# TensorE's order within a head pair: mask products in front of the value products

### What does this kernel compute?

```python
shift = silu(t) @ W_ada.T + b_ada
h = _ln(x, ln1_g, ln1_b) + shift
qkv = (h @ Wqkv.T).reshape(b, n, 3, H, HD)
q = _ln(qkv[:, :, 0].transpose(0, 2, 1, 3), qn_g, qn_b)
k = _ln(qkv[:, :, 1].transpose(0, 2, 1, 3), kn_g, kn_b)
v = qkv[:, :, 2].transpose(0, 2, 1, 3)
scores = einsum('bhnd,bhmd->bhnm', q, k) / sqrt(HD)
attn = softmax(scores, axis=-1)
o = einsum('bhnm,bhmd->bhnd', attn, v)
x = x + o.transpose(0, 2, 1, 3).reshape(b, n, H * HD) @ Wout.T
...   # gate, top-k tokens of each of 8 experts, their two layers, added back
```

### What was edited?

The mask products and two of their three waits move from in front of the score products to in front of the value products, directly behind the first chunk. The wait for `lo_ready` stays in front of the score products. Number, shape and operands of all products stay the same.

```diff
+                    if cur:
+                        need(prob_ready, u)
+                        need(max_ready, u + 1)
+                        par = hp % 2
+                        for hh in range(2):
+                            both = sc[:, hh * TT * N:(hh + 1) * TT * N].rearrange("p (j i n) -> p j i n", j=TT, i=TT)
+                            for it in range(TT):
+                                nc.tensor.matmul(both[:, :, it, :], m[par][:, hh * TT + it:hh * TT + it + 1].to_broadcast([P, P]),
+                                                 neg_ident[:, :].rearrange("p (o n) -> p o n", o=1).to_broadcast([P, TT, P]),
+                                                 start=(it == 0), stop=False)
                     if (cur and hp > 0) or (hp == 0 and prv):
                         need(prob_ready, u)
...
                         ins.then_inc(attended, 1)
                     if cur:
-                        need(prob_ready, u)
-                        need(max_ready, u + 1)
+                        par = hp % 2
                         need(lo_ready, u + 1)
-                        par = hp % 2
-                        for hh in range(2):
-                            both = sc[:, hh * TT * N:(hh + 1) * TT * N].rearrange("p (j i n) -> p j i n", j=TT, i=TT)
-                            for it in range(TT):
-                                nc.tensor.matmul(both[:, :, it, :], m[par][:, hh * TT + it:hh * TT + it + 1].to_broadcast([P, P]),
-                                                 neg_ident[:, :].rearrange("p (o n) -> p o n", o=1).to_broadcast([P, TT, P]),
-                                                 start=(it == 0), stop=False)
                         for jt in range(TT):
```

### Where does the old version spend its time?

How to read it: one execution, slowest core, us unless ns; L and a number is a source line. 1 busy time by engine, 2 the same in 40 slices (tenths; PEclk the granted TensorE clock), 3 DMA queues, 4 the chain that set the end, 5 groups by cost and what they waited for, 6 DMA issues and landing times.

```text
span 1207.3 us, 24525 instructions
## 1 busy us (share of the span) xinstructions
PE 1086.6 (90%) x8291; PEld 837.7 (69%) x8291; DVE 799.6 (66%) x1600; ACT 774.2 (64%) x1454; POOL 581.0 (48%) x616
## 2 busy tenths in 40 slices
PE   4699999999999999999999999999983036999996
PEld 3467777777777777777777777777752035988995
DVE  7566657666766757666766757666655874777773
ACT  4486878777686878777686878777672004445541
POOL 3475645455554645455554645455561203355332
PEclk9799999999999999999999999999997567999998
DMA  4000000000001000000001000000004103455322
GB/s 174 18 2 27 11 27 19 17 17 17 23 12 35 9 25 17 17 17 17 20 14 35 9 26 17 17 9 18 12 22 186 6 19 115 117 171 132 107 25 29
DMA packets 32285, 48.60 MB, mean 40 GB/s; under 512 B 7920, under 2 KB 28528, under 8 KB 30960
## 3 DMA queue, kind: packets, MB, share of 16 engines
q1 hardware_dynamic: 26096, 39.49, 10.0%
q0 software_dynamic: 6144, 8.52, 3.9%
HBM read 35.29 MB, written 12.71 MB: 40 GB/s over the span
## 4 chain that ended last, share of the span: by engine, by line
PE 84%; DVE 7%; POOL 3%; issue 2%; ACT 1%; DMA 1%; SPq 0%; DVEq 0%; POOLq 0%; ACTq 0%
PE ch L481 14%; PE ch L482 12%; PE ch L483 12%; PE av L1358 10%; PE sc L1383 9%; PE sc L1374 5%; PE pq L1336 5%; PE av L1362 5%; PE mx L1394 2%; DVE hit L737 2%; PE sc L481 1%; PE sc L483 1%; PE sc L482 1%; PE ch L1408 1%; PE ch L1321 1%
## 5 line engine op out<-in xcount | busy, mean ns | idle before, releaser
L962 POOL TENSOR_TENSOR qk_lo<-qkT,qk_hi 128x512 fp32r<-128x512 f32 x128 | 169.6, 1325 | 254.3 <-ACT qk_hi L1041 231.3
L957 POOL TENSOR_TENSOR prob_sum<-prob 128x512 f32<-128x512 f32 x128 | 165.2, 1291 | 79.0 <-ACT prob L1061 79.0
L1216 DVE TENSOR_TENSOR av<-av,rec 128x256 f32<-128x256 f32 x128 | 55.2, 431 | 210.8 <-ACT rec L1057 210.8
L481 PE MATMUL ch<-w_hi,hT_lo 128*128 128x512 f32 x384 | 172.5, 449 | 6.7 <-DVE w_lo L1123 6.7
L1061 ACT ACTIVATE prob<-sc 128x1024 f32<-128x1024 f32 x128 | 130.9, 1022 | 40.7 <-PE sc L1383 40.7
L1235 DVE TENSOR_REDUCE m<-mx 128x4 bf16<-128x1024 f32 x128 | 155.4, 1214 | 0.8 <-PE mx L1394 0.8
L482 PE MATMUL ch<-w_lo,hT_hi 128*128 128x512 f32 x384 | 153.0, 398 | 0.0
L483 PE MATMUL ch<-w_hi,hT_hi 128*128 128x512 f32 x384 | 152.8, 398 | 0.0
L860 DVE TENSOR_TENSOR qn<-raw,rstd 128x512 f32<-128x512 f32 x128 | 121.8, 1009 | 36.1 <-POOL rstd L924 36.1
L1358 PE MATMUL av<-prob,V 128*64 128x256 f32 x1024 | 138.8, 392 | 2.1 <-ACT prob L1061 2.1
L967 POOL TENSOR_TENSOR o_lo<-oT,o_hi 128x256 fp32r<-128x256 f32 x128 | 100.7, 786 | 26.2 <-ACT o_hi L1066 26.2
(11 more groups left out here) (202 smaller groups left out, 2795.4 us busy)
## 6 DMA issues: line engine op xcount, KB each, us to landing
fcw<-experts SPq DMA_DIRECT2D x8, 2048.0 KB, 9.1
x_sb<-x SPq DMA_DIRECT2D x16, 256.0 KB, 2.8
xr_sb<-x SPq DMA_DIRECT2D x16, 256.0 KB, 2.8
out<-tok SPq DMA_DIRECT2D x16, 256.0 KB, 2.2
rows_dram<-xh SPq DMA_DIRECT2D x16, 256.0 KB, 2.2
prob<-w_qkvT SPq DMA_DIRECT2D x2, 512.0 KB, 7.3
qn<-w_qkvT SPq DMA_DIRECT2D x2, 512.0 KB, 8.2
V<-w_qkvT SPq DMA_DIRECT2D x2, 512.0 KB, 7.8
```

What stands on the lines that cost most here:

```text
L481: nc.tensor.matmul(psum, l_lo, r_hi, start=first, stop=False)
L957: nc.gpsimd.tensor_tensor(prob_sum[(hp - 1) % 2][:, :, :], pr[:, :, 0, :], pr[:, :, 1, :], ALU.add).then_inc(prob_summed, 1)
L962: nc.gpsimd.tensor_tensor(qk_lo[par][:, :], qkT[par][:, :], qk_hi[par][:, :].bitcast(F32), ALU.subtract).then_inc(lo_ready, 1)
```

### What were the times without the change?

| | |
|---|---|
| time, median of 3 runs | 1210.76 us (1208.67 to 1211.9) |
| the profiled execution's own time | 1209.09 us |
| its span | 1207.3 us |
| TensorE matmuls busy | 1086.6 us, 90% |
| VectorE busy | 799.6 us, 66% |
| ScalarE busy | 774.2 us, 64% |
| GpSimd busy | 581.0 us, 48% |
| mean granted TensorE clock | 0.956 of full speed |
| chain that ended last | TensorE 84%, VectorE 7%, GpSimd 3% |

### What was predicted before the run?

TensorE, without idle time, was taken to bound the batch loop. Losses of 1.3, 0.6 and 0.7 us less 0.3 saved gave 2.3 us a batch, about 36 over 16 batches, taken as 33: 1244 us, range 1216 to 1264.

### What happened to the run time?

The kernel now needs 2.1% more time.

The changed kernel takes 1235.94 us (median of 4 runs, 1234.04 to 1236.94) against 1209.91 us: 26.0 us more, a ratio of 1.0209 with a 95% interval of 1.0192 to 1.0226. TensorE's work is unchanged, the span is longer.

A forecast was written before the change was run, and what follows sets the result against it.

The forecast's parts named there:

- The main cause: At the mask products' new place: VectorE's reduction to the row maxima ends too late in some head pairs, so TensorE waits.
- The steps that would wait: Fourth and fifth head pair: maxima ready about 0.6 and 0.97 us after the value products' start; 1.3 and 0.6 us lost.
- The sixth to eighth: Head pairs where loop and TensorE's work are about equally long: 0.7 us lost over the three.
- The saved switch: From chunk to mask products: 0.10 us less, as both use the whole array; at most 13 us in all.
- the wait feeds itself: Later value products delay ScalarE's reciprocals, VectorE's division and the next reduction: 0.6 us more at the fifth head pair.
- net of 2.3 us a batch: Losses from the fourth to eighth head pair less 0.3 us of saved switches in the first three, over 16 batches.
- The strongest case against: Maxima early enough in all but two head pairs, VectorE absorbs later divisions, switch saved everywhere: about 1205 us; faster 0.12.

### Why was the prediction right, and where its sum was off?

The prediction was 1244 us, in a range of 1216 to 1264, with slower at 0.82; the kernel took 1235.94 us against 1209.91, 2.1% slower.

**The main cause, as forecast.** The mask products need the row maxima, and at the new place, some 1.5 us earlier in the step, VectorE has not finished them in three steps of eight. TensorE, which had no idle time in the middle batches, waits 2.15 us there in each batch, and up to 1.8 us a step in the last one. Shown: with constants in place of the maxima, and no wait for them, the same order took 1195.68 us, so the wait, with what follows from it, is worth 40.3 us. With the early place in steps 3, 4 and 7 alone the kernel took 1237.96 us, in the other five alone 1207.1. The granted clock is not the cause in these batches: it is 1.00 of full speed in both kernels.

**The steps that would wait.** The prediction named the fourth and fifth head pair of a batch (steps 3 and 4). Both wait, by 0.95 and 0.91 us. The sixth to eighth, which it had in one term, lose 0.29 us in the eighth, 0.09 in the seventh and nothing in the sixth.

**The saved switch, as forecast in kind and size.** The value products started 0.33 us behind the chunk's last one, where chunk products follow each other by 0.23; the mask products now follow by 0.24. The prediction put this at 0.10 us a step, at most 13 us; with the wait taken away a batch is 0.73 us shorter, 0.09 us a step. That kernel became 14.3 us faster, 10.2 us of it in the 14 middle batches; the rest lies in the first and last batch, where the mask products fill time in which TensorE waited for something else. The Trainium skill, page "TensorEngine Tiling (Array Packing)", section "Key Properties", has it that changing the tiling mode drains TensorE; the trace agrees so far as the step from the full array to half of its columns takes 0.33 us and the one where the full array stays 0.24 us, but no run shows that it is a drain that makes the difference.

**The step that missed: "the wait feeds itself".** The prediction let the later value products add to every next step: 1.3 us in the fourth, 0.6 more in the fifth, 0.7 over the sixth to eighth, 2.6 us in all. Measured are 0.95, 0.91 and 0.38, 2.24 us; that the sum of the first two comes out near its 1.9 us is luck. With the mask products left late in step 3 alone, step 4's distance from chunk to mask products grew from 1.15 to 1.58 us. The wait of step 3 feeds the next one only in part: it brings step 4's maxima 0.42 us later, but it holds TensorE itself back by 0.85 us, and so step 4's wait is shorter with it than without. Without it the maxima of step 4 come late by ScalarE's and VectorE's own queues (a division, the next pair's copies, the squares, the reciprocals, the next division, row statistics, head sums), and TensorE's pause gives these time. The fifth head pair's wait (step 4) came from work in front of the reduction: with the reduction moved ahead of row statistics and head sums the step lost its wait and the kernel took 1223.81 us. A loop through the division may exist: with the reduction moved in front of the division, the waits left steps 3, 4 and 7, but steps 5 and 0 then waited 0.70 and 0.75 us, at 1229.17 us; the later division is not shown alone there.

**Two terms mis-sized.** The prediction kept the saved switch only in the first three steps, 0.3 us; it is there in nearly all, about 0.73 us. So its net of 2.3 us a batch was 1.45 us in most batches, and the kernel is 19.8 us behind after 15 of them, where 15 times 2.3 would be 34.5. (16 times 2.3 is 36.8 us, not the 36 that the prediction wrote before it took 33.) And it priced the last batch like the others, at 2.3 us, by TensorE having no idle time in the batch loop; that holds for the middle batches only, and before the change TensorE already waited 2.1 us for prob and 1.9 us for its sums between 845 and 945 us. The last batch took 6.8 us more, with waits of up to 1.8 us a step where there are no chunks for TensorE to work on meanwhile, and with the granted clock at about half of full speed for 6.6 us in all, where it had been 1.00; the clock's part in the 6.8 us is open. The two errors go opposite ways, and 33 us became 26: the number is as near as it is partly by luck.

**The other side.** The strongest case against, about 1205 us, was that only those two steps would lack their maxima and the switch be saved everywhere. Both hold, but for the 0.38 us, and the kernel is slower all the same: the two waits cost 1.86 us a batch, and the switch saves 0.73.

### What carries over to other kernels?

Before a product moves ahead in a saturated engine's order, compare the end of each of its operands' producers with the new start, step by step and not for one typical step: here four steps of eight gained about 0.09 us each, one next to nothing, and three lost up to 0.95 us. A place that needs a fresh operand may be worth moving only where the operand is early, or after its producer has been moved ahead of work that nobody waits for. A pause of the busiest engine gives the others time, so the waits of neighbouring steps need not add up: here, taking away one of 0.95 us made a batch only 0.42 us shorter (55.83 to 55.41).

### What did the runs show of the hardware?

The order of products has a price of its own: the same number of mask, value and score products takes 0.09 us less a step when the mask products, over the full array, stand next to the chunk rather than between products that use half of its columns and products that use half of its rows; with no waits a batch became 0.73 us shorter, 1.3% of its 54.38 us. It came in steps without a chunk too, which had not been expected: in step 2, from the start of the transposes in front to the next products, 0.53 us before (389.12 to 389.65) and 0.44 us with the mask products next (437.19 to 437.63, the run with constants).

The granted clock fell in the last batch of the changed kernel and in no stretch of the last batch before: it was still 1.00 after a first wait of 1.8 us (902.0 to 907.5), and 0.51 of full speed from 911.0 to 914.1, after a second one.
